# Attention product one step later in a software-pipelined attention block on one core

**Trace summary.** The page is one execution under the profiler, slowest core; times in us unless marked ns, Lnnn a source line. Parts: engine busy times, 40 slices in busy tenths (PEclk is TensorE's granted clock), DMA queues, the critical chain, the costliest instruction groups (busy, mean ns, idle before and its releaser), DMA issues.

```text
span 145.4 us, 3025 instructions
## 1 busy us (share of the span) xinstructions
PE 131.1 (90%) x954; PEld 73.9 (51%) x954; DVE 87.1 (60%) x188; ACT 107.9 (74%) x340; POOL 108.2 (74%) x179
## 2 busy tenths in 40 slices
PE   5976899999999999999997999899999999999720
PEld 5864466576576576576574764643442222222100
DVE  1466787787798888788786457573563323322310
ACT  3356668879879879879879587697756998898800
POOL 2448699699699799699699999978574057777740
PEclk9999999999999999999999999999999999999996
DMA  4479896532422422422424889899869929975541
GB/s 128 102 259 347 222 330 236 147 85 68 144 79 65 144 77 74 144 69 80 144 65 106 291 241 316 275 268 318 255 188 252 324 42 336 305 312 198 196 170 38
DMA packets 26927, 27.05 MB, mean 186 GB/s; under 512 B 3552, under 2 KB 22176, under 8 KB 26400
## 3 DMA queue, kind: packets, MB, share of 16 engines
q1 hardware_dynamic: 23536, 14.16, 32.7%
q0 software_dynamic: 3008, 12.58, 25.8%
q10 hardware_dynamic: 368, 0.12, 0.3%
HBM read 14.27 MB, written 12.58 MB: 185 GB/s over the span
## 4 chain that ended last, share of the span: by engine, by line
POOL 45%; PE 32%; issue 15%; ACT 2%; ACTq 1%; POOLq 1%; DVE 1%
POOL pn L291 15%; PE wide L453 13%; PE wide L469 10%; POOL xn L282 7%; POOL xn L272 7%; POOL rstd L263 4%; POOL rstd L255 3%; POOL ffn_in L301 3%; PE wide L352 3%; POOL var L259 2%; POOL neg L260 1%; PE wide L427 1%; ACTq L45 1%; ACT probs L545 1%; POOL var L251 1%
## 5 line engine op out<-in xcount | busy, mean ns | idle before, releaser
L545 ACT ACTIVATE probs<-wide,neg_max 128x128 f32<-128x128 f32 x128 | 45.0, 376 | 10.3 <-DVE neg_max L604 10.3
L291 POOL TENSOR_TENSOR pn<-probs,inv_sum 128x512 f32<-128x512 f32 x32 | 33.3, 1041 | 9.5 <-DVE inv_sum L610 9.4
L579 ACT ACTIVATE hidden<-wide 128x1024 f32<-128x1024 f32 x32 | 31.1, 1021 | 7.1 <-PE wide L453 7.1
L604 DVE TENSOR_REDUCE neg_max<-wide 128x4 f32<-128x512 f32 x32 | 21.8, 685 | 11.8 <-PE wide L372 11.8
L545 ACT ACTIVATION_READ_ACCUMULATOR probs<-wide,neg_max 128x1 f32 x128 | 27.5, 215 | 0.0
L383 PE MATMUL wide<-ident,pn 128*128 128x128 f32 x128 | 20.4, 282 | 4.1 <-POOL pn L291 3.9
L642 DVE TENSOR_TENSOR ffn_in<-wide,ffn_in 128x512 f32<-128x512 f32 x16 | 11.1, 691 | 20.2 <-PE wide L469 20.2
L453 PE MATMUL wide<-ffn_in,up_sb 32*128 32x512 f32 x128 | 20.6, 639 | 0.0
L308 POOL DMA_INDIRECT out<-ffn_in,out_index x16 | 15.7, 980 | 5.7 <-issue 3.7
L301 POOL DMA_INDIRECT ffn_in<-scratch,out_index x12 | 12.3, 1028 | 8.8 <-DMA scratch<-turned 6.4
L372 PE MATMUL wide<-kqv,xn 64*128 64x128 f32 x256 | 18.6, 285 | 0.2 <-ACT kqv L568 0.2
(11 more groups left out here) (50 smaller groups left out, 168.9 us busy)
## 6 DMA issues: line engine op xcount, KB each, us to landing
scratch<-turned SPq DMA_DIRECT2D x32, 256.0 KB, 2.8
x_all<-in_x SPq DMA_DIRECT2D x2, 1024.0 KB, 10.1
x_all<-in_x SPq DMA_DIRECT2D x4, 256.0 KB, 3.4
x_all<-in_x SPq DMA_DIRECT2D x2, 512.0 KB, 6.1
ctx_all<-in_ctx SPq DMA_DIRECT2D x1, 512.0 KB, 6.7
ctx_all<-in_ctx SPq DMA_DIRECT2D x2, 128.0 KB, 2.8
ctx_all<-in_ctx SPq DMA_DIRECT2D x1, 256.0 KB, 5.8
up_sb<-in_up SPq DMA_DIRECT2D x1, 256.0 KB, 6.4
```

Of the source, the lines that this page charges most:

```text
L291: pool.tensor_tensor(pn[q % 2][b][:, :, :], probs[q % 2][b][:, :, :], inv_sum[:, q, b, :].unsqueeze(2).to_broadcast([P, NT, M]), ALU.mult) ...
L545: last = act.activation(probs[q % 2][b][:, t, :], score_bank[b][:, t * M:(t + 1) * M], ACT.Exp, bias=neg_max[:, q, b, t:t + 1], accum_out= ...
L579: act.activation(hidden[n % 4][:, :, :], wide_of(n)[:, :, :], ACT.Gelu).then_inc(s_gelu, 1)
L604: dve.tensor_reduce(neg_max[:, q, b, :], score_bank[b].rearrange("n (t m) -> n t m", t=NT), AX.X, ALU.max, negate=True).then_inc(s_max, 1)
```

**Timings so far.**

| what | before |
|---|---|
| time, median of 3 | 149.68 us (147.8 to 149.76) |
| profiled execution: its time, its span | 147.22 us, 145.4 us |
| busy, TensorE matmul | 131.1 us, 90% of the span |
| busy, GpSimd | 108.2 us, 74% |
| busy, ScalarE | 107.9 us, 74% |
| busy, VectorE | 87.1 us, 60% |
| mean granted TensorE clock | 0.991 of full speed |

**Task.**

```python
xn = layernorm(x)                                  # over the last axis, 512
q, k, v = Wq @ xn, Wk @ ctx, Wv @ ctx              # 64 x 64 weights, per batch
probs = softmax(q.T @ k / sqrt(64))                # 512 x 128 per batch
x1 = x + tanh(g_xattn) * (Wskip @ xn + v @ probs.T)
t = layernorm(x1).reshape(2048, 512)[:, perm].reshape(2048, 16, 32)
t = gelu(t @ up) @ down                            # per head: 32 -> 128 -> 32
out = x1 + tanh(g_ffn) * t.reshape(2048, 512)[:, unperm]
```

**Modification.** The attention product of pair i-2, not of pair i-1, is made in step i, and it stands between the first transposes of pair i-1 and the scores of pair i; the transposes of the result move one step later as well (pair i-3). VectorE adds the residual of pair i-2 at the head of its step, ahead of the maximum, and takes the statistics of it before those of `x`. GpSimd's second layer norm and ScalarE's copy of the transposed result follow a step later, and the first four gathers are issued in steps 12 to 15 instead of 11 to 14. In the tail there is then one more attention product, one more group of result transposes, residual and layer norm.

```diff
 # GpSimd step(i)
-                if has(i - 1):
-                    rstd_2(i - 1, i)
-                    layernorm_2(i - 1)
+                if has(i - 2):
+                    rstd_2(i - 2, i - 1)
+                    layernorm_2(i - 2)
...
-                if 11 <= i < 11 + NT:
-                    gather(0, i - 11)
+                if 12 <= i < 12 + NT:
+                    gather(0, i - 12)
...
             gather(1, 0)
+            step(PAIRS)
             gather(1, 1)
-            step(PAIRS)
+            step(PAIRS + 1)
 # TensorE
             def step(i):
                 probs_transposes(i - 1, 0)
+                attention(i - 2)
                 scores(i)
                 probs_transposes(i - 1, 1)
                 skip(i - 1)
                 keys_values(i + 2)
-                attention(i - 1)
-                turn(i - 2)
+                turn(i - 3)
...
             probs_transposes(z, 0)
+            attention(z - 1)
             up_unit(0)
             probs_transposes(z, 1)
             skip(z)
+            turn(z - 2)
             up_unit(1)
             attention(z)
 # ScalarE
             def step(i):
-                store_turned(act, copy, i - 3)
+                store_turned(act, copy, i - 4)
...
-            store_turned(act, copy, PAIRS - 3)
+            store_turned(act, copy, PAIRS - 4)
 # VectorE
             def step(i):
+                residual(i - 2)
                 maximum(i, 0)
                 store_pt(dve, dve.tensor_copy, i - 1, 1)
                 maximum(i, 1)
...
                 inverse(i, 0)
+                x1_stats(i - 2)
                 x_stats(i + 3 if i == 0 else i + 4)
-                residual(i - 1)
                 inverse(i, 1)
-                x1_stats(i - 1)
...
-                x1_aggregate(i - 1)
+                x1_aggregate(i - 2)
...
             store_pt(dve, dve.tensor_copy, z, 0)
+            residual(z - 1)
             store_pt(dve, dve.tensor_copy, z, 1)
+            x1_stats(z - 1)
+            x1_aggregate(z - 1)
+            store_turned(dve, dve.tensor_copy, z - 2)
             residual(z)
```

**Effect.** New time over old: 1.0948, so slower.

The kernel after takes 162.6 us (median of four, 161.2 to 163.64) against 149.03 us of the kernel before (median of four, 147.8 to 149.76). It is slower by 13.6 us. Some executions of either kernel are slow ones, and by the fast ones alone it takes 1.0948 times as long, 95% interval 1.0895 to 1.1.

What follows compares the result with a forecast made beforehand. The prediction took a ring of latencies through four engines to bound the attention steps. Steps 14 us, plus tail 2, minus gathers 2, made 14 us more: 163.5 us forecast, range 160 to 166 us.

Steps and rivals of the forecast that it cites:

- A ring through four engines sets the step: Attention steps: maximum, exponentials, reciprocal, normalisation, transposes and next scores wait in turn, 5.50 us a step before the change.
- TensorE's total work: Rival, attention steps: it sets the 5.5 us; reordering costs only the tail, time near 149.5 us; within 2%: 0.06.
- The product adds about 1.0 us to 14 steps: Attention steps except step 1: scores wait for the product, so a step grows to 6.5 us, 14 us in all.
- the step of 5.50 us held no slack: Attention step before the change: one turn through the four engines takes 5.50 us, without slack.
- The tail gets one more product and one more group of transposes, 2 us: Tail, where TensorE runs back to back: product 1.0 us and result transposes 1.02 us more.
- The gathers give 2.2 us back: Steps with gathers, where GpSimd is overfull: 2.2 us beyond 15 steps of 5.5 us, hidden by steps of 6.5 us.
- The residual at the head of VectorE's step costs nothing: Head of VectorE's step: the residual ends before the scores do, so it adds no time.
- The sum: Whole kernel: 14 us for the steps + 2 for the tail - 2 for the gathers = 14 us, about 163.5 us.

**Why the prediction was right, and where its sizes were off.**

**The main cause.** The attention product, 1.01 us on TensorE, was put between the transposes of the probabilities and the next scores, on a ring of latencies that sets the length of an attention step: a chain of waits that closes on itself from one step to the next. The step grew from 5.48 to 6.42 us, and 14 steps pay for it. With the product moved ahead of those transposes, and all else of the change kept, ten steps took 5.52 us in the mean, and the kernel took 148.39 us, 0.7% over the kernel before (0.3% to 1.0%), instead of 162.6 us.

**A ring through four engines sets the step, not TensorE's total work.** It held. Scores, maximum, exponentials, reciprocal, normalisation, transposes and the next scores wait for each other in turn. With four transposes a pair left out of the kernel before, just under 0.5 us of TensorE's work, the step fell to 5.42 us in the last four steps ahead of the gathers, not to about 5.0. And the two kernels that differ only in where the product stands have the same work for TensorE and yet take 1.0948 and 1.0067 times the kernel before. TensorE was 90% busy before, and without a pause in the attention steps read (5.44 and 5.51 us), which looks like the limit; but what stood behind the scores in its order held up the ring by 0.06 us a step and no more. GpSimd does not set the step either. It was busy 5.34 us in one of two successive steps before and 4.36 us in the next, yet these steps too took 5.44 and 5.51 us, and at the end of the second it idled 1.05 us until the reciprocal came:

```profile
72.16 1.04 POOL L291 TENSOR_TENSOR pn<-probs,inv_sum 128x512 f32<-128x512 f32 x1 [1.05 <-DVE inv_sum L610]
```

TensorE could not shift the product out of the way by itself. The Trainium skill, page "TensorE: Matmul & The Clock Gate", section "The mechanism", states that matmuls start and end in program order, without reordering. By that rule the product stays where it is written. The trace agrees: the last input of the product at 66.46 us had been stored by 63.55 us, TensorE then idled 0.90 us up to 65.88 us, and still the product came behind the transposes, and the scores 1.01 us after it.

**The product adds about 1.0 us to 14 steps.** Right in its mechanism, a little too large: the step grew by 0.94 us (6.42 - 5.48), so 14 steps cost 13.2 us and not 14. What was wrong is the claim that the step of 5.50 us held no slack. Before, TensorE was so full that in the step read the transposes began 0.20 us after the normalisation had ended (67.69 to 67.89 us), behind the result transposes of an earlier pair; after, they began 0.06 us behind it (65.82 to 65.88). Without that queue the ring is 5.42 us, as the kernel with four transposes a pair left out shows: 1.68 us from the normalisation to the scores, 1.21 to the maximum, 2.53 to the next normalisation. After the change the first link is 2.69 us, which is 1.68 + 1.01, and the other two are the same; 5.42 + 1.01 = 6.43.

**The tail gets one more product and one more group of transposes, 2 us.** It held, nearly. The stretch from the last pair's first normalisation to the end of the span grew by 1.8 us (49.23 to 51.04): 1.01 us for the product and 0.88 us for the transposes in the chain after.

**The gathers give 2.2 us back.** Nearly so. The four steps with gathers before took 6.95, 5.82, 5.81 and 5.43 us, 2.1 us over four plain ones. After, GpSimd's gathers fit into the longer steps: all 14 are 6.42 or 6.43 us long, the three of them with a gather too. Part of the 2.2 us lay elsewhere: the first step of the kernel before, which has no gather, took 5.91 us.

**The residual at the head of VectorE's step costs nothing.** It held. The residual waits 1.37 us for the product and still ends 0.4 us before the scores release the maximum. With that wait and ScalarE's wait for the product taken away, and the product left in the ring, the step was still 6.42 us and the kernel took 161.61 us in the mean of two executions.

**The sum.** 13.2 + 1.8 - 2.1 = 12.9 us, against 13.6 us between the medians; 14 us was forecast. The spans of the two profiled executions lie 15.4 us apart. The rest of that is 1.8 us before the first normalisation (11.45 and 13.27 us) and 0.65 us in the first step (5.91 and 6.56 us), which has no product yet; see the last section. How much of this start is in the medians is not shown. That the forecast came so near is in part luck: the 14 steps cost 0.8 us less than forecast, and a longer start, of which the forecast says nothing, works the other way.

**What to carry to other kernels.**

Before moving work on a busy engine, draw the ring that closes from one step to the next and ask on which side of the engine's wait the work will stand: with the same 1.01 us of matmuls ahead of the wait for the normalised probabilities a step took 5.52 us (5.48 before the change), and 6.42 us with them behind it. A share of 90%, or even of all of a step, does not make an engine the limit; compare the step with the sum of the ring's links, and leave out some of the engine's work to see whether the step follows. Independent work that is to fill a gap on an engine that keeps its order must be written ahead of the instruction that waits.

**What the runs showed of the hardware that was not expected.**

- **Half a product costs a whole one.** The two matmuls of the product, of 64 columns each, took 1.08 us together and 1.07 us one alone; cut apart, they cost TensorE 1.01 us more a step. The Trainium skill, page "TensorEngine Tiling (Array Packing)", section "When to Use Tiling", has column tiling by a factor of 2 for a left operand whose free dimension is 64, as it is here; the trace agrees, with 1.08 us for both.
- **Less work was followed by a slower TensorE.** In the profiled execution with four transposes a pair left out, TensorE was busy 0.37 us of 78 to 80 us (1.01 us before), and its granted clock read 0.73 and 0.50, the lower of its levels, in the next two windows of 2 us (1.00 in both before); the scores took 1.61 us instead of 1.16. The Trainium skill, page "TensorE: Matmul & The Clock Gate", section "What's actually happening", has two levels, 1.2 and 2.4 GHz, set by how busy the engine has been; the 0.50 agrees with it.
- **The start differs between profiled executions.** The first scores, at full granted clock in both by the trace's windows, took 1.16 us before and 2.08 us after:

```profile
6.67 1.16 PE L372 MATMUL wide<-kqv,xn 64*128 64x128 f32 x16 [0.22 <-ACT kqv L568]
```

```profile
6.77 2.08 PE L373 MATMUL wide<-kqv,xn 64*128 64x128 f32 x16
```

The instructions up to there are the same. What TensorE did next was slow too: eight warm-up matmuls took 1.91 us after and 1.06 before, and the second scores 1.85 and 1.16 us; from 17.19 us on, the times were those of the kernel before. By the second pair's first normalisation the kernel after was 2.47 us behind (17.36 and 19.83 us). With the product moved ahead of the transposes, or cut in two halves, the first scores also took 2.08 us in the profile, with the other engines' waits for the product taken away 1.79 us, and in the kernel before with transposes left out 1.16 us. Whether the change has a part in it stays open; it isn't the cause of the 0.94 us in each step, which come after it.
